# A sparse expert stage in 46 slots of 128 rows instead of 30 of 256

**Profiler page.** How to read it: one execution, slowest core, us unless ns; L and a number is a source line. 1 busy time by engine, 2 the same in 40 slices (tenths; PEclk the granted TensorE clock), 3 DMA queues, 4 the chain that set the end, 5 groups by cost and what they waited for, 6 DMA issues and landing times. The chain is left out here.

```text
span 6483.0 us, 88554 instructions
## 1 busy us (share of the span) xinstructions
PE 4904.6 (76%) x26716; PEld 2496.1 (39%) x26716; DVE 3718.2 (57%) x7292; ACT 2115.6 (33%) x3799; POOL 1915.3 (30%) x1734
## 2 busy tenths in 40 slices
PE   5888888855928997459999999954799838886241
PEld 3555555424713333234444444433233314443131
DVE  3877877851026666646666666655566555554501
ACT  2222222112315564223333333321465514443010
POOL 1666666623221110003333343410111001110033
PEclk8999999977968999779999999977899969998565
DMA  4333333313622221000000000000222112220034
GB/s 126 87 85 83 90 86 84 84 42 128 201 59 73 60 66 26 13 26 1 1 0 0 0 0 0 1 5 8 70 64 67 37 44 62 65 63 18 6 121 94
DMA packets 267548, 348.00 MB, mean 54 GB/s; under 512 B 109048, under 2 KB 192122, under 8 KB 262204
## 3 DMA queue, kind: packets, MB, share of 16 engines
q1 hardware_dynamic: 226620, 250.92, 14.6%
q0 software_dynamic: 40704, 94.24, 5.3%
HBM read 252.99 MB, written 90.70 MB: 53 GB/s over the span
## 5 line engine op out<-in xcount | busy, mean ns | idle before, releaser
L2571 DVE TENSOR_REDUCE neg_max<-ps_scores 128x1 f32<-128x512 f32 (+3 forms) x1536 | 916.8, 621 | 575.6 <-PE ps_scores L2217 317.0
L2441 ACT ACTIVATE exps<-ps_scores_T 128x512 f32<-128x512 f32 (+3 forms) x1536 | 798.1, 543 | 867.2 <-PE ps_scores_T L2232 505.7
L1432 POOL DMA_INDIRECT gathered<-kv_table,row_index x768 | 791.7, 1031 | 498.6 <-DVE sampled L1845 230.4
L2217 PE MATMUL ps_scores<-k_stack,q_stack 96*128 96x512 bf16 (+4 forms) x1536 | 570.1, 372 | 117.4 <-DVE neg_max L2571 88.6
L1625 PE MATMUL ps_picked<-ctx_T,kv_parts 128*64 128x512 bf16 x5376 | 611.9, 382 | 9.0 <-DVE ctx_T L1822 5.6
L617 DVE TENSOR_TENSOR exps<-ps_scores_T,max_spread 128x1024 f32<-128x1024 f32 x256 | 313.2, 1224 | 505.6 <-PE ps_scores_T L397 439.9
L2232 PE MATMUL ps_scores_T<-q_stack,k_stack 98*128 98x512 bf16 (+4 forms) x1536 | 555.0, 363 | 54.1 <-DMA q_stack<-max_parts 26.3
L1822 DVE TENSOR_SCALAR ctx_T<-index_all,key_numbers 128x1024 bf16<-128x1024 f16 x896 | 382.6, 489 | 192.1 <-PE ps_picked L1625 144.0
L537 ACT ACTIVATE exps<-exps 128x1024 f32<-128x1024 f32 x256 | 270.5, 1057 | 448.1 <-DVE exps L617 448.1
L1625 PEld LDWEIGHTS ps_picked<-ctx_T,kv_parts 128*64 128x64 bf16 x5376 | 293.8, 110 | 306.5 <-issue 40.8
L199 PE MATMUL turned<-ident,normed 128*128 128x128 f32 x576 | 118.8, 385 | 357.6 <-DVE normed L163 267.9
(11 more groups left out here) (444 smaller groups left out, 8273.2 us busy)
## 6 DMA issues: line engine op xcount, KB each, us to landing
index_all<-index_rows SPq DMA_DIRECT2D x224, 256.0 KB, 3.4
q_parts_dram<-q_parts SPq DMA_DIRECT2D x144, 128.0 KB
k_parts_dram<-k_parts SPq DMA_DIRECT2D x144, 128.0 KB
q_stack<-q_parts_dram SPq DMA_DIRECT2D x96, 192.0 KB
k_stack<-k_parts_dram SPq DMA_DIRECT2D x96, 192.0 KB
kv_table<-kv_rows SPq DMA_DIRECT2D x128, 128.0 KB
gathered<-kv_table,row_index POOLq DMA_INDIRECT x768
q_stack<-q_parts_dram SPq DMA_DIRECT2D x96, 128.0 KB
```

The lines of the kernel that those rows point to most:

```text
L1432: nc.gpsimd.indirect_dma_start(got[x][:, t, n - pen[hp], h, :], None, table[u][hp // 2], bass.IndirectOffsetOnAxis(ap=row_idx[u][:, t, hp, ...
L2217: ins = nc.tensor.matmul(ps_s[u % 2][:, :keys(t)], stack["q"][c][:MAX_ROW, hh, t * P:(t + 1) * P], stack["k"][c][:MAX_ROW, hh, :keys(t)], ...
L2441: nc.scalar.activation(exps[i % 2][:, h, q0:], ps_t[u % 2][:, q0:], ACT.Exp).then_inc(exp_done, 1)
L2571: nc.vector.tensor_reduce(neg_max[ahead[1] % 2][:, u:u + 1], ps_s[u % 2][:, :keys(t)], AX_X, ALU.max, negate=True).then_inc(maxed, 1)
```

**Old kernel.**

| | before |
|---|---|
| median of 3 runs, us | 6476.26 (6465.47 to 6484.62) |
| the profiled execution's own time, us | 6484.83 |
| its span, us | 6483.0 |
| PE busy, us | 4904.6 (76%) |
| DVE busy, us | 3718.2 (57%) |
| ACT busy, us | 2115.6 (33%) |
| POOL busy, us | 1915.3 (30%) |
| moved by DMA, MB | 348.00 |

**Computes.**

```python
B, S, D, E, F = (2, 512, 256, 14, 512)
x = h.reshape(-1, Dd)                       # 4096 tokens of 256
logits = x @ router_w
assignments = jnp.argmax(logits, axis=-1)
probs = jax.nn.softmax(logits, axis=-1)
weights = jnp.take_along_axis(probs, assignments[:, None], axis=1)[:, 0]
hid = jnp.einsum('nd,edf->nef', x, w1) + b1
hid = jax.nn.gelu(hid, approximate=False)
all_out = jnp.einsum('nef,efd->ned', hid, w2) + b2
sel = jnp.take_along_axis(all_out, assignments[:, None, None], axis=1)[:, 0, :]
moe_out = (sel * weights[:, None]).reshape(Bb, Ss, Dd)
...
x = x + _L0_ffn_ref(_layernorm(x, axis=-1), ...)
```

**Change tried.** The stage is called with one block of 128 rows per slot (R = 1) instead of two, and with 46 slots instead of 30. The table of sorted rows, and the zeroing of it at the start, shrink from 7,680 to 5,888 rows.

```diff
-SLOTS0, SLOT_ROWS = 30, 30 * 2 * P
+SLOTS0, SLOT_ROWS = 46, 46 * P
...
-            sparse_experts_stage(nc, C, d["L0_experts"], E0, share0, ACT.Gelu, 2, SLOTS0, 1, d["lower"], d["L0_b2"])
+            sparse_experts_stage(nc, C, d["L0_experts"], E0, share0, ACT.Gelu, 1, SLOTS0, 1, d["lower"], d["L0_b2"])
```

**Outcome.** New time over old: 1.0164, so slower.

The changed kernel takes 6586.12 us as the median of 6 runs (6571.99 to 6599.56), the kernel before 6479.66 us in its runs beside them (6465.47 to 6495.26). The ratio is 1.0164, with a 95% interval from 1.0143 to 1.0185: 106 us slower.

What follows compares the result with a forecast made beforehand. The weight-buffer refill loop was taken to bound the slot loop: 8.1 + 3.2 + 0.55 + 1.85 + 0.46 = 14.16 us per two slots, 326 us for 46, 76 over 250, taken as 70. Forecast 6546 us, range 6518 to 6566.

Steps and rivals of the forecast that it cites:

- the one that gave no cost to anything outside the slot loop: Rest of the kernel: less zeroing at the start is off the path, scatter and gather don't change; no time added.
- The length of the slot loop: Changed stage: 7.08 us per slot, 326 us for 46 slots, 76 us more than 250.
- the time until a buffer is refilled: Slot loop: a weight buffer is refilled only after its slot's output is evicted; this loop takes 14.16 us per two slots.
- The hidden layer: TensorE in each slot: 16 weight loads of 190 ns stay and alone take 3.04 us; put at 3.2 us.
- The sum of the loop: Refill loop per two slots: fetch 8.1, hidden layer 3.2, last Gelu about 0.55, output 1.85, eviction 0.46, making 14.16 us.
- the time from an eviction to the start of the slot that reuses its buffer: Slot loop: the fetch of a slot's weights, not halved by the change; 8.16 us before, put at 8.1.
- the output: TensorE in each slot: halves with the rows, from 3.71 to about 1.85 us.
- The way to the other side: Slot loop: refill falls to 5 us, TensorE binds with 248 us, kernel ends near 6474 us; no separate chance given.

**Why the prediction was wrong.**

The prediction was 6546 us, with a range up to 6566; measured were 6586.12 us, outside it. The step that failed is the one that gave no cost to anything outside the slot loop: stages with untouched source cost about 38 us. The length of the slot loop was met, but by luck, as its mechanism was wrong. Point by point:

- **Main cause: 46 weight fetches, one at a time.** The change makes the slots smaller but fetches 1 MB of weights for each of them, and GpSimd issues a fetch only after the one before has landed: 1.27 us from the weights' issue to b2's, 4.80 to b2's landing, 0.88 to the next issue, 6.95 us in medians and 7.13 in the mean. In 16 of the 45 cases the buffer came free later still, and the fetch was issued 1.5 us after the eviction that freed it. Forty-five such periods are 321 of the 325.9 us that the slot loop takes; before, 30 slots took 258.0 us and the fetch had slack. With the weights fetched for two slots alone, the loop fell to 256.0 us and the stage to 409.3 us, where it was 411.7 before the change. That the fetches would make the loop longer was forecast.
- **How the fetch sets the pace was wrong.** The prediction took the pace from the time until a buffer is refilled, 14.16 us per two slots with two buffers. A third buffer would have spread that over three slots, but the loop with three took 332.2 us against 325.9. What binds is the issue: row numbers copied on GpSimd, a drain, then the fetch, and that sequence stays behind the landing of the fetch in flight. With the numbers written by VectorE, 21 of 45 fetches were issued before that landing, by up to 1.0 us, and the loop took 312.4 us.
- **The hidden layer was mis-sized.** The prediction held it at 3.2 us, because its 16 weight loads are recorded at 190 ns each. It takes 2.05 us at full clock: the records of the loads overlap, 16 of them in 1.86 us. The Trainium skill, "TensorE: Matmul & The Clock Gate", section "LDWEIGHTS (loading the stationary operand)", puts a load's nanoseconds at its columns divided by 1.2, which is an estimate of 107 ns for 128 columns; the trace is near that with 1.86 / 16 = 116 ns a load, and far from the recorded 190. The trace before had the same form in its wide attention, with the same two times:

```profile
3415.45 1.86 PEld L364 LDWEIGHTS ps_mixed<-w_v,kv_chunk 128*128 128x128 f32 x16 [0.81 <-issue]
3415.45 2.05 PE L364 MATMUL ps_mixed<-w_v,kv_chunk 128*128 128x128 f32 x16
```

- **The clock was left out.** Where TensorE had been busy for 91% of the loop it is busy for 68%, it waits for the fetches 44 times and 94.5 us in all, and the granted clock of the loop fell from 0.99 to 0.91, that is, it dropped to the 1.2 GHz level now and then. Slots that met such a drop show a hidden layer of up to 3.8 us, and its mean over the loop is about 2.45.
- **The sum of the loop met the trace for wrong reasons.** Forecast were 326 us, found 325.9; per two slots 14.16 us were forecast and are found in the mean. But the hidden layer was taken for 3.2 us and has a mean of 2.45, while the time from an eviction to the start of the slot that reuses its buffer was taken for 8.1 us and is 8.61, and the output for 1.85 and is 2.07. That these cancelled is luck.
- **The step that put the time outside the range: everything else was held to stay as it was.** The prediction named only the zeroing, the scatter and the gather, and put the other stages at nothing without a reason. Stages with untouched source became about 38 us longer: with the weights fetched for two slots alone, the changed stage was as long as before and the kernel still 34 us longer. About 13 of the 38 repeat: the wide attention stage took 1413.8 and 1413.5 us before, 1426.6 and 1427.0 after. With one block of rows per slot the unrolled slot code of TensorE and VectorE is shorter, so all code behind it moved in the program, and in five of the eight batches of wide attention nine blocks of 16 KB were fetched anew, and such a batch took 173.7 to 174.9 us, where it took 171.3 before. With as many unused instructions put back, the stage took 1412.0 us and those fetches were gone, while the changed stage kept its 479.7 us. In the run where VectorE got four more instructions and TensorE none, the 63 fetches stayed, which points to TensorE's program. With three weight buffers, whose unrolled loops are longer, the stage took 1414 us with 19 fetches.
- **The rest of the 38 us goes for the most part with lost clock in later stages, and is only partly explained.** The last self-attention took 676 to 677 us at a clock of 0.94 in both profiles before, 697.6 and 687.2 us at 0.91 and 0.92 after. From the third batch's start to the eighth's that is 376.4 and 376.9 us at a clock of 1.00 before, and 392.4 and 389.4 us at 0.96 after. With the weights fetched for two slots alone, which leaves TensorE's and VectorE's programs as long as in the changed kernel, the stage took 697.7 us; with VectorE writing the row numbers it took 672.5 us, with the unused instructions put back 680.5, and with three weight buffers 684. So the three profiles in which TensorE's and VectorE's programs have the changed kernel's length are the three longest of eight. Why the clock falls more often there in some programs than in others stays open.
- **The way to the other side** was that fetches of both buffers overlap freely, or that their landing is mostly contention with row traffic. The fetches of two slots did not overlap at all, and with half the rows in a slot the landing came 4.80 us after b2's issue, 5.21 before.

**What to carry to other kernels.**

When a loop is cut into more and smaller turns, list what each turn pays whatever its size, and ask of each such transfer whether two of them can be in flight at once: look at the idle time ahead of an issue whose semaphores are long met. Here even with the fetches gone the loop of smaller slots only reached the old time (256.0 us against 258.0), as the load of the next rows stands behind the store of the last ones. And when unrolled code changes its length, compare the packets on the instruction queue stage by stage: loops far behind the edit can begin to fetch their code again.

**What the runs showed of the hardware.**

- GpSimd's copy, drain and indirect DMA: the issue never came less than 0.86 us after the landing of the indirect DMA before, in the kernel before, in the changed one and with three buffers. Without the copy and drain it came up to 1.0 us ahead of it. Which of the two holds it was not told apart.
- A loop of TensorE can run without instruction fetches in one program and fetch nine blocks of 16,384 bytes in each of five turns in another, with the same instructions in it: 19 against 63 packets in the stage, 13 us. The Trainium skill, "Runtime: NRT & Kernel Launch", section "Instruction fetch mechanics", says that an engine's instruction memory, 128 KiB on TensorE, is refilled in blocks of 16 KiB, and that a taken branch to a target outside the current window of two pages forces a fetch before execution goes on. The trace agrees on the size of the packets, but not on a window of two pages: before, four of the eight turns fetched no such block, though a turn has 746 matmuls and takes nine blocks where it does fetch. Nine blocks are one more than 128 KiB would hold; how many are held was not measured.
- The self-attention's length goes with the granted clock: 672.5 us at the shortest and 697.7 us at the longest over eight profiles, with VectorE's work in it the same to 1 us.
